# The second layer's attention worked by pairs of head groups

**Profiler page.** One profiled execution on the slowest core, in us unless ns is written; L12 is line 12 of the kernel. 1 busy time (PEld: TensorE's weight loads), 2 busy tenths in 40 slices (PEclk: granted clock), 3 DMA queues, 4 the chain that ended last, 5 costly groups with the idle time before them and its releaser, 6 DMA issues.

```text
span 259.0 us, 5552 instructions; the slowest of 8 cores (254.0 to 259.0 us)
## 1 busy us (share of the span) xinstructions
PE 240.5 (93%) x2002; PEld 195.2 (75%) x2002; DVE 151.0 (58%) x351; ACT 142.3 (55%) x484; POOL 128.4 (50%) x143
## 2 busy tenths in 40 slices
PE   4979989999999989988999999999979998899994
PEld 2847867888888868856888888887759886677773
DVE  3516587555648975525555555542563248899863
ACT  1356656466666632557655566552335447776760
POOL 2087735758667773108422552441633976773000
PEclk9968999999999999999999999999988999999999
DMA  4969997243230003000100000000000000000000
GB/s 90 215 120 246 239 287 244 61 131 97 74 92 0 3 0 94 23 1 0 42 0 3 0 3 0 1 3 0 18 1 0 3 0 0 3 3 15 4 15 25
DMA packets 11005, 13.95 MB, mean 54 GB/s; under 512 B 993, under 2 KB 7778, under 8 KB 10978
## 3 DMA queue, kind: packets, MB, share of 16 engines
q1 hardware_dynamic: 10832, 13.53, 19.8%
q10 hardware_dynamic: 146, 0.07, 0.1%
HBM read 13.27 MB, written 0.33 MB: 53 GB/s over the span
## 4 chain that ended last, share of the span: by engine, by line
PE 78%; DVE 11%; ACT 5%; issue 2%; POOL 2%; DMA 1%; DVEq 0%; POOLq 0%; ACTq 0%
PE pA L664 18%; PE pB L664 14%; PE pY L664 12%; PE pS L664 12%; PE pO L664 8%; PE pT_ L742 6%; ACT prob L530 3%; PE pS L816 2%; DVE nmx L1094 2%; PE pY L974 2%; PE pT_ L974 1%; DVE oT L1114 1%; DMA ident<-in_ident 1%; PE pS L810 1%; DVE prob L1046 1%
## 5 line engine op out<-in xcount | busy, mean ns | idle before, releaser
L530 ACT ACTIVATE prob<-pS,nmx 128x128 f32<-128x128 f32 x160 | 56.4, 379 | 26.8 <-DVE nmx L1094 26.8
L391 POOL TENSOR_TENSOR prob<-prob,rden 128x512 f32<-128x512 f32 x40 | 40.8, 1040 | 55.4 <-DVE rden L1103 55.2
L1094 DVE TENSOR_REDUCE nmx<-pS 128x4 f32<-128x512 f32 x40 | 25.7, 685 | 31.3 <-PE pS L664 31.3
L530 ACT ACTIVATION_READ_ACCUMULATOR prob<-pS,nmx 128x1 f32 x160 | 34.8, 217 | 0.0
L521 ACT ACTIVATE pT<-pT_ 128x512 f32<-128x512 f32 x29 | 17.6, 608 | 30.4 <-PE pT_ L742 30.2
L1088 DVE COPY kT<-pB 128x512 f32<-128x512 f32 x20 | 13.8, 689 | 21.9 <-PE pB L664 21.9
L742 PE MATMUL pT_<-ident,prob 128*128 128x128 f32 x160 | 24.5, 276 | 1.8 <-ACT pT L521 1.4
L664 PE MATMUL pS<-kT,qT 64*128 64x128 f32 x320 | 23.5, 286 | 1.6 <-ACT prob L530 1.3
L664 PEld LDWEIGHTS pS<-kT,qT 64*128 64x128 f32 x320 | 19.7, 189 | 6.2 <-issue 6.2
L742 PEld LDWEIGHTS pT_<-ident,prob 128*128 128x128 f32 x160 | 19.1, 141 | 6.2 <-issue 3.3
L664 PE MATMUL pO<-pT,V 128*64 128x128 f32 x320 | 21.9, 279 | 0.7 <-ACT pT L521 0.7
(11 more groups left out here) (247 smaller groups left out, 561.2 us busy)
## 6 DMA issues: line engine op xcount, KB each, us to landing
staging<-in_k SPq DMA_DIRECT2D x5, 320.0 KB, 7.5
staging<-in_v SPq DMA_DIRECT2D x4, 320.0 KB, 4.5
staging<-in_q SPq DMA_DIRECT2D x3, 320.0 KB, 3.9
strA<-in_wo SPq DMA_DIRECT2D x1, 800.0 KB, 10.2
strB<-in_wo SPq DMA_DIRECT2D x1, 800.0 KB, 7.2
staging<-in_q_rest SPq DMA_DIRECT2D x3, 240.0 KB, 4.7
row<-in_rows SPq DMA_DIRECT2D x1, 640.0 KB, 11.3
staging<-in_w SPq DMA_DIRECT2D x2, 320.0 KB, 2.9
```

What stands on the lines that cost most here:

```text
L391: pool.tensor_tensor(v, v, rden[:, u % 2, hh, :].unsqueeze(2).broadcast_to([P, B, N]), ALU.mult).then_inc(norm_done, 1)
L530: last = nc.scalar.activation(prob[:, u % 2, hh, b * N:(b + 1) * N], pS[hh][:, b * N:(b + 1) * N], ACT.Exp, bias=nmx[:, u % 2, hh, b:b + 1 ...
L1094: nc.vector.tensor_reduce(nmx[:, u % 2, hh, :], pS[hh][:, :].rearrange("p (b n) -> p b n", b=B), AX.X, ALU.max, negate=True).then_inc(m_do ...
```

**Old kernel.**

- time, median of 3 runs: 261.3 us (260.85 to 261.47)
- profiled execution: its time, span of the slowest core: 260.75 us, 259.0 us (cores 254.0 to 259.0)
- busy: TensorE, VectorE, ScalarE, GpSimd: 240.5, 151.0, 142.3, 128.4 us
- granted TensorE clock, slowest core, mean: 0.98
- layer 1's first scores start, last reciprocal starts: 212.0 us, 253.45 us
- one window on TensorE in the chain of waits, from 225.57 us: scores, transposes, values: 0.43, 0.44, 0.57 us
- exponential of one window, copy of one turned window (ScalarE): 0.628, 0.597 us

**Reference program.**

```python
def _L1_xattn_ref(hidden_states, encoder_hidden_states, Wq, Wk, Wv, Wk_ip, Wv_ip, Wo, bo):
    residual = hidden_states                      # (32, 128, 160)
    text = encoder_hidden_states[:, :77, :]       # (32, 128, 256) in all
    ip = encoder_hidden_states[:, 77:, :]
    q = _split_heads(hidden_states @ Wq.T, 20)
    k = _split_heads(text @ Wk.T, 20)
    v = _split_heads(text @ Wv.T, 20)
    out_text = _merge_heads(_attend(q, k, v, sm_scale))
    k_ip = _split_heads(ip @ Wk_ip.T, 20)
    v_ip = _split_heads(ip @ Wv_ip.T, 20)
    out_ip = _merge_heads(_attend(q, k_ip, v_ip, sm_scale))
    out = (out_text + out_ip) @ Wo.T + bo
    return out + residual
```

**Patch.** Windows go in rounds of two. A round's scores fill a pair of banks (`pS01` or `pAB`, in turn), and one maximum and one subtraction for each segment, and one exponential, serve both. Transposes lag two rounds and values three; four turned windows are kept in place of two. Query transposes come in groups of 4, 4, 2, 2, 4 and 4 windows, the first three before the feed-forward block's last product, into a ring of sixteen. Each of the twenty key tiles has its own place, so GpSimd writes them without waiting for scores. All batches share one bank `pO` for values and sums: ScalarE copies it out, and the next batch waits for that copy. For batches 0 to 2 ScalarE also copies the spread reciprocals, and GpSimd in place of VectorE does the product. The output product of batch 2 comes after the last values.

```diff
...
 WARM_UP, ROW_AT = 24, 2
 
 
-LAG1_T, LAG1_V = 2, 4
+ROUNDS = W1 // 2
+LAG1_T, LAG1_V = 2, 3
+SPLIT_ROUNDS = tuple(r for r in range(ROUNDS) if (2 * r + 1) % Q1 == 0)
 QGROUP = VCH // P
 GROUPS = W1 // QGROUP
-KBD_SLOTS = 8
-QUERY_AT = {4: 2, 6: 3}
+QGROUPS = [(0, 4), (4, 8), (8, 10), (10, 12), (12, 16), (16, 20)]
+QSLOTS = 16
 K_STACKS = 2
 
 
...
-        kbd = [split[name][i][:, k * T:(k + 1) * T] for name in ("k1", "v1") for i in range(2) for k in range(2)]
...
+        kbd = [split[name][i][:, k * T:(k + 1) * T] for name in ("k1", "v1", "q2") for i in range(2) for k in range(2)]
+        kbd += [split["k2"][i][:, :, :].rearrange("p k n -> p (k n)")[:, k * T:(k + 1) * T] for i in range(2) for k in range(5)]
+        qT1 = c_all[:, :, :, :].rearrange("p s k n -> p (s k n)")
...
+        pT_pairs = [[pT[:, 0, :], pT[:, 1, :]], [oT[:, :], v_flat[:, odd_at:odd_at + T]]]
...
+        pAB, pS01 = (es.enter_context(nc.psum_tensor(n, [P, 1024], F32)) for n in ("pAB", "pS01"))
+        pA, pB, pS0, pS1 = (pair[:, i * 512:(i + 1) * 512] for pair in (pAB, pS01) for i in range(2))
+        pT_, pO, pY0, pY1 = (es.enter_context(nc.psum_tensor(n, [P, 512], F32)) for n in ("pT_", "pO", "pY0", "pY1"))
+        pairs = [pS01, pAB]
...
-        x_banks = [pT_, pA]
+        x_banks = [pT_, pY1]
         q_at = [pS0[:, 0:C], pS1[:, 0:C], pY1[:, 0:C], pY1[:, C:2 * C]]
         pT1 = [pT_, pY0]
-        qT_at = [pY0 if j < 2 else pB for j in range(GROUPS)]
-        y1 = pA[:, 0:C]
-
-        o1 = [bank[:, 0:OGROUPS * N] for bank in (pO, pY1)]
-        sums1 = [bank[:, OGROUPS * N:OGROUPS * N + N] for bank in (pO, pY1)]
-        r1 = pA[:, 0:OGROUPS * N]
+        qT_at = [pY0, pY0, pT_, pY1, pY1, pY1]
+        y1 = pY1[:, 0:C]
+
+        o1, sums1 = pO[:, 0:OGROUPS * N], pO[:, OGROUPS * N:OGROUPS * N + N]
+        r1 = pY1[:, 0:OGROUPS * N]
...
             def block_keys(w):
 
                 pool.wait_ge(kT1_done, w // QGROUP + 1)
-                if w >= KBD_SLOTS:
-                    pool.wait_ge(s1_full, w - KBD_SLOTS + 1)
-                pool.tensor_tensor(kbd[w % KBD_SLOTS].rearrange("p (h n) -> p h n", h=QH),
+                pool.tensor_tensor(kbd[w].rearrange("p (h n) -> p h n", h=QH),
                                    kT1[:, w * N:(w + 1) * N].unsqueeze(1).broadcast_to([P, QH, N]),
                                    head_mask.unsqueeze(2).broadcast_to([P, QH, N]), ALU.mult).then_inc(kbd_done, 1)
 
...
             for b in range(K_STACKS, B):
                 key_halves(b)
             pool.wait_ge(const_in, 16 * 3)
-            for w in range(KBD_SLOTS):
+            for w in range(W1):
                 block_keys(w)
                 if w == 1:
                     value_parts(0)
-            value_parts(1)
-            residual(3)
-            for w in range(KBD_SLOTS, W1):
-                block_keys(w)
-                if w in (Q1 + LAG1_V + KBD_SLOTS - 1, W1 - 1):
-                    value_parts(2 if w < W1 - 1 else 3)
+                if w == 7:
+                    value_parts(1)
+                if w == 11:
+                    residual(3)
+            def attended(b):
+
+                pool.wait_ge(r1_copied, b + 1)
+                if b >= 2:
+                    pool.wait_ge(y1_full, b - 1)
+                pool.tensor_tensor(oT1[:, b % 2, :, :].rearrange("p k n -> p (k n)"), o_raw, r1_raw, ALU.mult).then_inc(o1_done, 1)
+
+            value_parts(2)
+            attended(0)
+            value_parts(3)
+            for b in range(1, B - 1):
+                attended(b)
 
         @block.scalar
         def _(act):
...
             def query_copy(j):
                 act.wait_ge(qT_full, j + 1)
-                if j >= 4:
-                    act.wait_ge(s1_full, QGROUP * (j - 3))
-                nc.scalar.activation(qT1[:, j % 4, :], qT_at[j][:, :], ACT.Copy).then_inc(qT1_done, 1)
+                w0, w1 = QGROUPS[j]
+                if w0 >= QSLOTS:
+                    act.wait_ge(s1_full, w1 - QSLOTS)
+                to = qT1[:, w0 % QSLOTS * N:(w0 % QSLOTS + w1 - w0) * N]
+                nc.scalar.activation(to, qT_at[j][:, 0:(w1 - w0) * N], ACT.Copy).then_inc(qT1_done, 1)
 
             def query_high(b):
 
-                act.wait_ge(q_full, b + 1)
+                act.wait_ge(q_full, b + 1 if b < 2 else B)
                 q = q_at[b].rearrange("p (g d) -> p g d", g=Q1).unsqueeze(2).broadcast_to([P, Q1, 2, 32])
                 nc.scalar.activation(q_stack[b][:, :, 0:2, :].bitcast(F32R), q, ACT.Copy).then_inc(qhi_done, 1)
 
...
                 if t == 2:
                     query_copy(0)
             nc.scalar.activation(warm[:, 1:2], warm[:, 0:1], ACT.Exp)
...
+            def turned_copies(r):
+                for i in range(2):
+                    w = 2 * r + i
                     act.wait_ge(t1_full, w + 1)
-                    if w >= 2:
-                        act.wait_ge(av1_full, w - 1)
-                    nc.scalar.activation(pT[:, w % 2, :], pT1[w % 2][:, :], ACT.Copy).then_inc(t1_done, 1)
-                w = s
-                if w < W1:
-                    act.wait_ge(sub1_done, w + 1)
-                    nc.scalar.activation(prob1[:, w % 4, :, :], prob1[:, w % 4, :, :], ACT.Exp).then_inc(e1_done, 1)
-                if s == 1:
+                    if r >= 2:
+                        act.wait_ge(av1_full, w - 3)
+                    nc.scalar.activation(pT_pairs[r % 2][i], pT1[i][:, :], ACT.Copy).then_inc(t1_done, 1)
+
+            def window_exps(r):
+                act.wait_ge(sub1_done, r + 1)
+                both = prob1[:, 2 * (r % 2):2 * (r % 2) + 2, :, :]
+                nc.scalar.activation(both, both, ACT.Exp).then_inc(e1_done, 1)
+
+            def attended_copy(b):
+                act.wait_ge(av1_full, Q1 * (b + 1))
+                if b >= 1:
+                    act.wait_ge(o1_done, b)
+                if b < B - 1:
+                    nc.scalar.activation(v_flat[:, o_at:r_at], pO[:, :], ACT.Copy).then_inc(o_copied, 1)
+                else:
+                    act.wait_ge(r1_done, B)
+                    nc.scalar.activation(o_raw, o1, ACT.Copy).then_inc(o_copied, 1)
+
+            def spread_copy(b):
+                act.wait_ge(r1_full, b + 1)
+                nc.scalar.activation(r1_raw, r1, ACT.Copy).then_inc(r1_copied, 1)
+
+            query_copy(1)
+            query_copy(2)
+            for r in range(ROUNDS + LAG1_V):
+                if r == 1:
                     input_copies(1)
-                if s == 3:
+                if r in (5, 8, 10):
+                    attended_copy((5, 8, 10).index(r))
+                if 0 <= r - LAG1_T < ROUNDS:
+                    turned_copies(r - LAG1_T)
+                if r == 2:
                     for b in range(2, B):
                         query_high(b)
...
+                if r in (6, 9, 11):
+                    spread_copy((6, 9, 11).index(r))
+                if 3 <= r < 6:
+                    query_copy(r)
+                if r < ROUNDS:
+                    window_exps(r)
+            attended_copy(B - 1)
 
         @block.tensor
         def _(pe):
...
             def input_transposes(i):
 
                 pe.wait_ge(x_done, 3 + i)
-                if i == 1:
-                    pe.wait_ge(a_done, len(A_AT))
                 for k in range(2):
                     nc.tensor.transpose(x_banks[i][:, k * N:(k + 1) * N], xc[:, 2 * i + k, 0:P], ident[:, :])
                 for k in range(2):
...
                 mm(q_at[b], xTr[:, t], rest1[:, :], False, b != 2).then_inc(q_full, 1)
 
             def query_transposes(j):
-                pe.wait_ge(q_split, (QGROUP * j + QGROUP - 1) // Q1 + 1)
-                if j == 2:
+                w0, w1 = QGROUPS[j]
+                pe.wait_ge(q_split, (w1 - 1) // Q1 + 1 if j < 3 else B)
+                if j in (1, 4, 5):
+                    pe.wait_ge(qT1_done, j)
+                for w in range(w0, w1):
+                    b, g = divmod(w, Q1)
+                    last = nc.tensor.transpose(qT_at[j][:, (w - w0) * N:(w - w0 + 1) * N],
+                                               q_stack[b][:, g, :, :].rearrange("p s d -> p (s d)"), ident[:, :])
+                last.then_inc(qT_full, 1)
+
+            def window_scores(w):
+                r = w // 2
+                pe.wait_ge(kbd_done, w + 1)
+                pe.wait_ge(qT1_done, [w < w1 for _, w1 in QGROUPS].index(True) + 1)
+                if r == 0:
+                    pe.wait_ge(q_split, w + 1)
+                elif r == 1:
+                    pe.wait_ge(a_done, len(A_AT))
                     pe.wait_ge(b_done, len(B_AT))
-                elif j > 0:
-                    pe.wait_ge(qT1_done, j)
...
+                    pe.wait_ge(sub1_done, r - 1)
+                mm(pairs[r % 2][:, w % 2 * 512:w % 2 * 512 + 512], qT1[:, w % QSLOTS * N:(w % QSLOTS + 1) * N],
+                   kbd[w], True, True).then_inc(s1_full, 1)
+
+            def window_transposes(r):
```

(250 more changed lines are left out.)

11 lines of the change are left out of this document (removed).

**Forecast.** TensorE was taken to bound the last stage, its steady part unchanged: 261.3 + 0.6 (front) + 0.4 (tail) = 262.3 us, set at 262.1 for some chance of less at the front; 8 in 10 between 260.3 and 263.9.

**Effect.** Run time went down by 0.7%.

The changed kernel takes 259.19 us (median of 4 runs, 259.11 to 259.33), the kernel before 261.08 us beside it: ratio 0.993, 95% interval 0.991 to 0.9949. That is 1.9 us faster, where 262.1 us was forecast. The profiled execution took 259.11 us, its slowest core 257.1 us. Some executions run with one die at a lower granted clock and take up to 290 us; the ratios and intervals leave them out, and without them no median here moves by more than 0.1 us.

A forecast was written before the change was run, and what follows sets the result against it.

The forecast's parts named there:

- the two ends: Front and tail of the last stage: 0.6 us and 0.4 us more; the steady part between them stays as it is.
- The front: Around the residual: first exponential about 3 us later and twice as long, queries queue behind; 0.6 us more TensorE idle time.
- The tail: After the last values: 0.33 us addition enters the chain before the last reciprocal, some 0.1 us hand-over; 0.4 us more.
- A pair: VectorE's maxima and subtractions for two windows: four operations take about 2.7 us in place of 2.97.
- The strongest way to the other side: If TensorE's front waits are really VectorE's, the 0.74 us gap and as much after close: 260.0 us; no separate chance.

**Why the prediction was wrong.**

The forecast of 262.1 us rested on one sentence: that the change takes no work from TensorE, whose windows keep 0.43 us for scores, 0.44 for transposes and 0.57 for values, so that only the two ends count. That step failed. The amount of arithmetic is the same, but its cost depends on the order. The products with the values are 32 columns wide, on one quarter of the array's columns at a time; scores and transposes use all 128. In the kernel before each window turned into values and out again; the changed kernel mostly does the values of two windows in one go, near the end once those of three and once those of four, and only three windows' values stand alone: 10 groups in place of 19. The main cause of the faster time is that TensorE turns less often between the two widths: it does the same 502 products of this stage in 37.34 us of busy time in place of 39.84, 2.50 us less.

The kernel before had the turn in its rows: a score product took 0.43 us behind values but 0.23 behind full-width products, so 0.20 of the 0.43 us were no work on scores, and could be saved by order alone. Two windows took 2.88 us there and take 2.57 now, 0.31 for each group saved.

The cause was shown by undoing it alone: with four more groups of values (14 in all), and no other engine's operations changed, the kernel took 260.8 us in place of 259.2. In the stage itself it took 1.3 us more, of which 4 x 0.27 = 1.1 us are the turns. In these kernels TensorE's busy time between the first scores and the last reciprocal goes mainly by the number of groups, whatever the other engines do (in the two with values in pairs VectorE and ScalarE work on single windows):

| kernel | groups of values | TensorE busy, idle |
|---|---|---|
| before | 19 | 39.84, 1.56 us |
| before, VectorE relieved of one maximum | 19 | 39.71, 1.27 us |
| changed, four more groups | 14 | 38.34, 2.43 us |
| before, values in pairs | 10 | 37.78, 4.25 us |
| before, values in pairs, VectorE relieved | 10 | 37.49, 3.12 us |
| changed, VectorE's operations single | 10 | 37.49, 2.78 us |
| changed | 10 | 37.34, 2.12 us |

With the last reciprocal put first the busy time is 36.37 us, but there the output product of batch 2 (1.0 us) falls behind the end of the stretch.

The trace shows the turn as TensorE's weight load standing still with nothing to wait for (the last column). From the kernel after: the weight loads of values behind transposes, the next ones of the same values, and those of the scores behind them:

```profile
226.84 0.16 PEld L706 LDWEIGHTS pO<-oT,vz 128*32 128x32 f32 x8 [0.17 <-issue]
226.97 0.24 PEld L706 LDWEIGHTS pO<-oT,mask 128*32 128x32 f32 x8
...
227.85 0.30 PEld L706 LDWEIGHTS pAB<-q_lo,c_all 128*128 128x128 f32 x2 [0.20 <-issue]
```

The Trainium skill says, in "TensorEngine Tiling (Array Packing)", section Key Properties, that changing the tiling mode (not just the tile) drains the TensorE. The 0.17 us before a 32-column load behind transposes and the 0.20 us before a full-width load behind 32-column products, and none between products of one kind, agree with that. No run here changed the width alone, so that the drain and not something else in these products is the reason is not shown.

The other steps:

- The front. The forecast was that the first exponential comes later and twice as long, with 0.6 us more idle time. It started 2.25 us later (217.43 in place of 215.18) and took 1.06 us in place of 0.62. TensorE's waits there were 0.68 and 0.72 us, and are now 0.19, 0.63, 0.31 and 0.64: 0.37 us more. So the direction was right and the size somewhat high, but the way was right only in part: the wait for the queries of batches 2 and 3, which was to grow, is 0.64 us in place of 0.72, and the new waits are for the first pair's subtraction (0.63) and exponential (0.31).
- The tail. The forecast was 0.4 us, since the addition of batch 2's result enters the chain, while its output product only moves. The reciprocal now starts 1.36 us after the last values in place of 0.03, of which 1.03 us are the product, formerly ahead of these values. Against before the forecast holds; what it did not see is that the product too could be hidden. With the reciprocal put ahead of both the kernel took 258.0 us, 1.16 less.
- VectorE. A pair was forecast at 2.7 us of busy time in place of 2.97, and takes 2.56; from start to start it takes 2.39 in place of 2.66. That this lies off the path in the steady part is nearly right: with single operations again, and TensorE's new order kept, the kernel took 260.1 us, 0.9 us slower. The pairing keeps TensorE's waits short, mostly at the front.
- The strongest way to the other side was told as the gaps at the front closing, with 260.0 us. The time came out beyond it, at 259.2, and not in that way: these gaps grew.

The sum from single rows, an estimate: 9 x 0.31 = 2.8 us less for the turns, 0.37 more at the front and 0.33 more at the tail are 2.1 us less. Measured from the first scores to the last reciprocal it is 1.94 us less (41.40 to 39.46: 2.50 less busy, 0.56 more idle), and 1.9 in the times.

What stays open is how much of the time the grouping gains by itself. Put into the kernel before, it made TensorE's windows as short as in the changed kernel, but the time went to 261.7 us, 0.7 us slower, as batch follow-ups and the queries' gap left TensorE idle for 2.7 us more. With VectorE relieved of one maximum it came to 260.3 us, against 260.5 us with the same relief and values single, which is no difference clear of the intervals. So the saved time had to be kept from turning into waits, which the change does by its new order, the parts of GpSimd and ScalarE and VectorE's pairs together; their shares apart from VectorE's 0.9 us were not tried.

**What to carry to other kernels.**

Price TensorE's work by its sequence, not by its kinds: compare the same product behind its own kind and behind another in the trace (here 16 products cost 0.57 us alone, 1.01 for two sets), count the turns, and batch narrow products. "Busy 5.00 of 5.00" hides such turns; the period of the loop and the busy time summed over the whole stage show them. Work that is saved this way only shortens the kernel if no wait takes its place. Check at the end of a pipeline that the engine with the last long operation isn't made to wait for work that is due later anyway: putting the last reciprocal ahead of the addition of batch 2's result was worth 1.2 us.

**What the runs showed of the hardware.**

At a granted clock of 1.00, a turn from 128-column work to 32-column products costs about 0.13 us on the way in (16 products take 0.57 us, 32 take 1.01 and 48 take 1.45, so 0.44 for each 16 and 0.13 once) and 0.14 us to transposes (0.58 in place of 0.44) or 0.20 us to scores (0.43 in place of 0.23) on the way out. One VectorE operation on 616 elements a partition and one on 408 overlap to 1.20 us from start to start, two sets on 308 and 204 take 1.33 us (0.67 a set). So halving the number of operations saves about 0.06 us for each one dropped, and not the 0.14 us that the mean durations (0.41 and 0.68 us) suggest.
